# Reciprocals of the softmax row sums: computed on GpSimd and spread through a DRAM scratch instead of by TensorE

## Chip, cores and metric

The kernel runs on one core of a Trainium2 chip. The metric is the device time of one execution in microseconds; the median of several runs is compared.

## What is computed

The inputs have batch 4, 1024 queries, 1024 keys, width 512, 16 heads of 32, and 8 experts with a hidden width of 2048. The mask holds only ones in these inputs.

```python
def _L0_xattn_ref(q, k, v, mask, w_q, w_k, w_v, w_o, rel_emb):
    query = (q @ w_q.T).reshape(batch, seq_len, H, D_K).transpose(0, 2, 1, 3)
    ...
    scores = jnp.einsum('bhqd,bhkd->bhqk', query, key_) / jnp.sqrt(jnp.float32(D_K))
    scores = scores + rel_bias.transpose(2, 0, 1)[None]
    scores = jnp.where(mask, scores, -1000000000.0)
    attn = jax.nn.softmax(scores, axis=-1)
    x = jnp.einsum('bhqk,bhkd->bhqd', attn, value)
    ...
    return x @ w_o.T
...
x = x + _L0_xattn_ref(_layernorm(x, axis=-1), ctx_1024, ctx_1024, mask_Bx1xSxS2_bf1, ...)
x = x + _L0_ffn_ref(_layernorm(x, axis=-1), L0_ffn_w1, L0_ffn_b1, L0_ffn_w2, L0_ffn_b2)
```

## The kernel before

Three stages follow one another: projections, attention over 64 heads (4 batches of 16), and the expert feed-forward. In attention each head is cut into 8 tiles `t` of 128 queries: TensorE multiplies scores into PSUM, VectorE adds the bias and takes the row maximum, ScalarE takes the exponential and the row sum, TensorE transposes the probabilities three tiles later into one of three PSUM banks, and ScalarE or VectorE copies that bank out. The weighted values of a head are multiplied while the next two heads run, into one PSUM bank in which 4 chunks of 256 queries lie on 32 rows each, so that VectorE multiplies them by the reciprocal of the row sum in the third tile of the second head after. For that product the reciprocals (128 queries by 8 tiles) must be spread over the rows: VectorE takes the reciprocal, GpSimd cuts it into two f16 parts, TensorE turns them with one matmul ("sums", at `t` = 3) and spreads them with two more ("spread", at `t` = 5), and ScalarE copies the result of each out of PSUM. These two items stand in TensorE's order between transposes and scores, and in ScalarE's order between a copy and the next exponential. SyncE issues the loads of the next heads' operands, each pair of buffers when the head two before is through with them.

Of the kernel before, what the change touches and what calls it, by code (L numbers as in the profile page):

```python
# [34 lines left out]
P = 128  # L35
# [5 lines left out]
RECIP_SCALE = 1024.0  # L41
# [41 lines left out]
def project_phase(nc, s, io, scratch, keep):  # L83

    KT, TT, CH, D, NCH, QT = s.KT, s.TT, s.CH, s.D, s.NCH, s.QT
    with ExitStack() as ctx:
# [74 lines left out]
        @block.gpsimd  # L161
        def _(pool):

            ident, exchange, select = keep["ident"], keep["exchange"], keep["select"]
            pool.memset(ident[:], 0.0).then_inc(consts_ready, 1)
            pool.memset(exchange[:], 0.0).then_inc(consts_ready, 1)
            pool.memset(select[:], 0.0).then_inc(consts_ready, 1)
            pool.memset(minus_half[:], -0.5).then_inc(consts_ready, 1)
            pool.wait_ge(consts_ready, 4)
            pool.affine_select(out=ident[:], in_=ident[:], compare_op=ALU.not_equal, fill=1.0, base=0,  # L170
                               pattern=[[-1, P]], channel_multiplier=1).then_inc(consts_ready, 1)
            pool.affine_select(out=exchange[:], in_=exchange[:], compare_op=ALU.not_equal, fill=1.0,
                               base=-(P - 1), pattern=[[1, P]], channel_multiplier=1).then_inc(consts_ready, 1)


            for n, part in enumerate((HI, LO)):
                pool.wait_ge(consts_ready, 6 + n)
                pool.affine_select(out=select[:], in_=select[:], compare_op=ALU.not_equal, fill=1.0, base=-part * QT,
                                   pattern=[[-1, 2], [-2, 4], [0, s.DK]], channel_multiplier=1).then_inc(consts_ready, 1)
            pool.wait_ge(consts_ready, 8)  # L180
            pool.tensor_copy(keep["exchange_b"][:], exchange[:]).then_inc(consts_ready, 1)
            pool.tensor_copy(keep["exchange_h"][:], exchange[:]).then_inc(consts_ready, 1)

            def chunk(c):
                if later(c):
                    pool.wait_ge(x_normed, c * TT)
                pool.dma_start(x_in[:], x_rows[c]).then_inc(x_loaded, DMA)
                pool.wait_ge(moments_done, c + 1)
                settle(pool, pool_gate)
                pool.tensor_scalar(var_eps[:], moments[:, :, 1], 1.0, EPS, ALU.mult, ALU.add).then_inc(var_done, 1)  # L190
                pool.wait_ge(var_done, c + 1)
                pool.tensor_tensor(rstd[:], var_eps[:], minus_half[:], ALU.pow).then_inc(rstd_done, 1)
                if later(c):
                    pool.wait_ge(mask_read, c)
                pool.dma_start(m_in[:], mask_rows[c]).then_inc(m_loaded, DMA)

            chunk(0)
            with pool.Fori(1, NCH) as c:
                chunk(c)
# [172 lines left out]
        def _(pe):  # L372
            ident, exchange = keep["ident"], keep["exchange"]
            pe.wait_ge(consts_ready, 10)
# [253 lines left out]
def attend_phase(nc, s, io, scratch, keep):  # L628
# [16 lines left out]
    for t in range(QT):  # L645
        first_item.append(len(items))
        items += [("half", t, 0), ("half", t, 1)]
        if t == 3:
            items.append(("sums", t, 0))
        if t == 5:  # L650
            items.append(("spread", t, 0))
# [5 lines left out]
    spread_idx = items.index(("spread", 5, 0))  # L657
    sums_idx = items.index(("sums", 3, 0))

    def item_exists_at(n, idx):  # L660
        return not isinstance(n, int) or item_exists(n, idx)

    def by_act(idx):
        kind, t, h = items[idx]
        return kind != "half" or (t, h) in ACT_HALVES

    def item_exists(n, idx):
        kind, t, _ = items[idx]
        behind = 1 if kind != "half" or t < LAG else 0
        return 0 <= n - behind < NH  # L670
# [16 lines left out]
    def before_in_bank(n, idx):  # L687
# [3 lines left out]
        while True:  # L691
            m, j = back, k
            while j < 0:
                m, j = m + 1, j + PER
            if not isinstance(n, int):
# [11 lines left out]
    with ExitStack() as ctx:  # L707
# [8 lines left out]
        recip_scaled_up = sb("recip_scaled_up", [P, QT], F32)  # L716
        recip_cut = sb("recip_cut", [P, 2, 2, QT], F16)
        recip_T = sb("recip_T", [2 * QT, P], F16)
        spread = sb("spread", [P, 2, QC], F32)
# [17 lines left out]
        recip_scaled, recip_high, recip_low = sem("recip_scaled"), sem("recip_high"), sem("recip_low")  # L737
# [33 lines left out]
        def _(sp):  # L771
# [7 lines left out]

            def values_side(n, p):  # L780
# [9 lines left out]
            scores_side(1, 0)  # L790
            scores_side(1, 1)
            values_side(2, 0)
            with sp.Fori(2, NH // 2) as i:
                scores_side(i, 0)
                values_side(i * 2 - 1, 1)
                scores_side(i, 1)
                values_side(i * 2, 0)
            values_side(NH - 1, 1)
            for p in range(2):
# [4 lines left out]
        def _(pool):  # L804
# [4 lines left out]
            def cut_reciprocals(n, p):  # L809

                pool.wait_ge(recip_done, n)
                settle(pool, pool_gate)
                pool.tensor_scalar(recip_scaled_up[:], recip[:, 1 - p], RECIP_SCALE, 0.0, ALU.mult, ALU.add  # L813
                                   ).then_inc(recip_scaled, 1)
                pool.wait_ge(recip_scaled, n)
                settle(pool, pool_gate)
                pool.tensor_copy(recip_cut[:, 1 - p, HI], recip_scaled_up[:]).then_inc(recip_high, 1)
                pool.wait_ge(recip_high, n)
                pool.tensor_tensor(recip_cut[:, 1 - p, LO], recip_scaled_up[:], recip_cut[:, 1 - p, HI],
                                   ALU.subtract).then_inc(recip_low, 1)  # L820
# [14 lines left out]
            def head(i, p, masked):  # L835
                n = i * 2 + p
                for t in range(QT):
                    if masked and real(n):
                        penalties(i, p, t)
                    if t == 2 and real(n, 1):  # L840
                        cut_reciprocals(n, p)
# [12 lines left out]
        def _(dve):  # L854
            dve.sem_inc(o_ready, 1)

            def head(i, p):
                n = i * 2 + p
                for t in range(QT):
                    if t == LAG and real(n, 2):  # L860

                        dve.wait_ge(values_ready, n - 1)
                        dve.wait_ge(read_act, count(n, spread_idx - PER, "act"))
# [4 lines left out]
                        dve.scalar_tensor_tensor(out=o_head[:, p], in0=values, scalar=OUT_SCALE / RECIP_SCALE, in1=spread[:, p],  # L868
# [14 lines left out]
                    if t == 1 and real(n, 1):  # L883
                        dve.wait_ge(probs_ready, QT * n)
                        dve.reciprocal(recip[:, 1 - p], row_sum[:, 1 - p]).then_inc(recip_done, 1)  # L885
# [15 lines left out]
        def _(act):  # L901
            def head(i, p):
                n = i * 2 + p
                for t in range(QT):
# [13 lines left out]
                    for idx in range(first_item[t], PER if t == QT - 1 else first_item[t + 1]):  # L918
# [5 lines left out]
                        if kind == "half":  # L924
                            m_par = p if t >= LAG else 1 - p
                            unit = (t - LAG) % QT
                            if unit == 0 and real(n, 2):
                                act.wait_ge(values_ready, n - 1)
                            act.copy(probs_T[:, m_par, 4 * h:4 * h + 4, unit * P:(unit + 1) * P],  # L929
                                     bank.rearrange("p (k q) -> p k q", q=P)).then_inc(read_act, 1)  # L930
                        elif kind == "sums":
                            act.copy(recip_T[:], bank[0:2 * QT, 0:P]).then_inc(read_act, 1)
                        else:
                            if real(n, 2):
                                act.wait_ge(o_ready, n - 1)
                            act.copy(spread[:, 1 - p], bank[:, 0:QC]).then_inc(read_act, 1)
# [3 lines left out]
        def _(pe):  # L940
            exchange, exchange_b, exchange_h = keep["exchange"], keep["exchange_b"], keep["exchange_h"]
            select = keep["select"]
# [18 lines left out]
            def head(i, p, masked):  # L961
                n = i * 2 + p
                for t in range(QT):
# [17 lines left out]
                    for idx in range(first_item[t], PER if t == QT - 1 else first_item[t + 1]):  # L981
# [5 lines left out]
                        if kind == "half":  # L987
                            if h == 0:
                                pe.wait_ge(probs_ready, QT * n + t - LAG + 1)
                            for k in range(4):  # L990
                                kt = 4 * h + k
                                ins = pe.transpose(bank[:, k * P:(k + 1) * P],  # L992
                                                   probs[:, (t - LAG) % 4, kt * P:(kt + 1) * P], exchange[:])
                        elif kind == "sums":
                            pe.wait_ge(recip_low, n)
                            ins = pe.matmul(bank[0:2 * QT, 0:P], recip_cut[:, 1 - p].rearrange("p a u -> p (a u)"),
                                            exchange_h[:], start=True, stop=True)
                        else:
                            pe.wait_ge(read_act, count(n, sums_idx, "act"))
                            for u in range(2):  # L1000
                                ins = pe.matmul(bank[:, u * P:(u + 1) * P],
                                                select[:, u].rearrange("r c d -> r (c d)"), recip_T[:],
                                                start=True, stop=True)
# [382 lines left out]
def build(nc, io):  # L1386
# [5 lines left out]
        "o": nc.dram_tensor("o_scratch", [2, s.NH * s.DK, s.S], F16),  # L1392
        "rel": nc.dram_tensor("rel_scratch", [s.NH, s.REL], F32).ap(),
    }
    with ExitStack() as ctx:
# [6 lines left out]
            "exchange_h": sb("exchange_h", [P, P], F16),  # L1402
            "select": sb("select", [2 * s.QT, 2, 4, s.DK], F16),
# [53 lines left out]
```

## Time and profile before

| | |
|---|---|
| time, median of 3 runs | 2107.98 us (2106.82 to 2109.37) |
| the profiled execution | 2107.98 us, span 2106.4 us |
| busy share of the span | TensorE 98%, VectorE 70%, ScalarE 60%, GpSimd 12% |
| busy between 600 and 1200 us (attention) | TensorE 598.2, VectorE 532.5, ScalarE 551.2, GpSimd 115.3 us; granted clock 1.00; DMA share 0.37 |
| one head, from one "sums" matmul to the next | 800.22 to 816.12 us: 15.90 us |
| VectorE in that head | reciprocal at 813.03 us; product of the head before it at 815.44 us |
| end of attention | last reciprocal at 1319.58 us, last product at 1327.32 us |

Busy time counts matmuls, copies and other arithmetic, not the issuing of DMAs. Matmul ends are modelled, so the steps between starts tell more of TensorE than its busy share does.

### The profile page before, as it was taken

What the parts mean: (1) busy time and instruction counts of PE and PEld (TensorE: products, weight loads), DVE (VectorE), ACT (ScalarE), POOL (GpSimd) and SP (SyncE); (2) the same over time, 40 slices, a digit from 0 to 9 for tenths busy, and PEclk for the clock granted to TensorE, in tenths of its full rate; (3) what the DMA queues carried; (4) which work ended last, traced back from release to release, by engine and by line L of the source; (5) the groups of instructions that cost most, each with busy time, mean ns of one, the idle gap of its engine ahead of it and who ended that gap; (6) DMA issues with size and microseconds to landing.
All of it is one profiled execution on the core that took longest, in us unless ns stands there. A gap on an engine that the chain in (4) does not pass through costs nothing. (4 is left out here: it accounts for less than half of the span.)

```text
span 2106.4 us, 44956 instructions
## 1 busy us (share of the span) xinstructions
PE 2072.5 (98%) x14482; PEld 1164.2 (55%) x14482; DVE 1477.7 (70%) x2467; ACT 1262.6 (60%) x2199; POOL 257.3 (12%) x547
## 2 busy tenths in 40 slices
PE   8999999999999999999999999799999999999999
PEld 5455546666666666666666666444444444444444
DVE  5655538888888888888888888565455555545442
ACT  4333339999999999999999999433233232323221
POOL 1100001211221121121121121100000000000000
PEclk9999999999999999999999999899999999999999
DMA  7766574333333333433433333353333343423200
GB/s 214 201 169 171 142 212 145 109 104 116 117 104 110 123 104 106 124 106 102 128 104 103 124 109 95 131 189 122 128 117 127 117 139 105 160 103 126 80 21 20
DMA packets 261813, 259.41 MB, mean 123 GB/s; under 512 B 152272, under 2 KB 202576, under 8 KB 261712
## 3 DMA queue, kind: packets, MB, share of 16 engines
q1 hardware_dynamic: 241744, 213.62, 32.7%
q0 software_dynamic: 20032, 45.30, 7.1%
q8 instruction: 23, 0.38, 0.1%
q14 instruction: 14, 0.11, 0.0%
HBM read 216.20 MB, written 42.47 MB: 123 GB/s over the span
## 5 line engine op out<-in xcount | busy, mean ns | idle before, releaser
L879 DVE CUSTOM_DVE_ANT_0 biased<-ps_attend,skew 128x1024 f32<-128x1024 f32 x512 | 624.2, 1220 | 117.7 <-PE ps_attend L975 98.0
L916 ACT ACTIVATE probs<-biased,neg_max 128x1024 f32<-128x1024 f32 x512 | 588.1, 1149 | 71.0 <-DVE neg_max L879 53.2
L992 PE MATMUL ps_attend<-exchange,probs 128*128 128x128 f32 x4096 | 553.3, 275 | 4.6 <-ACT probs_T L929 1.1
L992 PEld LDWEIGHTS ps_attend<-exchange,probs 128*128 128x128 f32 x4096 | 472.7, 141 | 138.6 <-ACT probs_T L929 29.7
L1175 ACT ACTIVATE hidden<-ps_feed,b1T 128x512 f32<-128x512 f32 x128 | 88.0, 687 | 506.5 <-PE ps_feed L1347 506.4
L1347 PE MATMUL ps_feed<-xT,w_cut 128*128 128x512 f16 x1536 | 349.8, 379 | 1.4 <-DVE xT L1237 1.4
L1357 PE MATMUL ps_feed<-w_cut,h_cut 128*128 128x512 f16 x1536 | 350.9, 379 | 0.0
L929 ACT COPY probs_T<-ps_attend 128x512 f32<-128x512 f32 x576 | 321.1, 568 | 15.2 <-PE ps_attend L992 15.2
L975 PE MATMUL ps_attend<-k_parts,q_parts 128*128 128x512 f16 x1024 | 310.0, 385 | 4.4 <-issue 3.6
L895 DVE COPY probs_T<-ps_attend 128x512 f32<-128x512 f32 x448 | 304.3, 679 | 1.3 <-PE ps_attend L992 1.2
L955 PE MATMUL ps_attend<-probs_T,v_head 128*32 128x256 f32 x4096 | 273.7, 385 | 0.6 <-DVE o_head L868 0.6
L1269 DVE CAST h_cut<-hidden 128x512 f16<-128x512 f32 x128 | 54.5, 425 | 298.6 <-ACT hidden L1175 298.6
L1347 PEld LDWEIGHTS ps_feed<-xT,w_cut 128*128 128x128 f16 x1536 | 150.2, 98 | 182.8 <-DVE xT L1237 1.8
L1357 PEld LDWEIGHTS ps_feed<-w_cut,h_cut 128*128 128x128 f16 x1536 | 150.2, 98 | 178.3 <-DVE h_cut L1271 0.5
L955 PEld LDWEIGHTS ps_attend<-probs_T,v_head 128*32 128x32 f32 x4096 | 107.1, 109 | 87.5 <-issue 43.1
L975 PEld LDWEIGHTS ps_attend<-k_parts,q_parts 128*128 128x128 f16 x1024 | 69.2, 97 | 122.5 <-issue 107.6
L239 ACT ACTIVATE qk_cut<-ps_project 128x512 f16<-128x512 f32 x64 | 37.9, 597 | 126.6 <-PE ps_project L436 118.5
L325 DVE SCALAR_TENSOR_TENSOR qk_cut<-ps_project,qk_cut 128x512 f16<-128x512 f32 x64 | 43.6, 687 | 83.9 <-ACT qk_cut L239 83.7
L813 POOL TENSOR_SCALAR recip_scaled_up<-recip 128x8 f32<-128x8 f32 x64 | 12.4, 193 | 714.0 <-DVE recip L885 714.0
L597 POOL DMA_DIRECT2D o_scratch<-o_cut x128 | 90.1, 704 | 45.2 <-POOL o_cut L594 42.3
L916 ACT ACTIVATION_READ_ACCUMULATOR probs<-biased,neg_max 128x1 f32 x512 | 95.4, 186 | 0.0
L1323 PE MATMUL ps_feed<-woT,o_in 128*128 128x512 f16 x384 | 90.6, 388 | 3.3 <-PEq L707 2.4
(92 smaller groups left out, 1554.4 us busy)
## 6 DMA issues: line engine op xcount, KB each, us to landing
weights_in<-in_w SPq DMA_DIRECT2D x128, 512.0 KB, 4.2
skew<-rel_scratch SPq DMA_DIRECT2D x64, 960.0 KB, 4.7
q_parts<-q_scratch SPq DMA_DIRECT2D x128, 128.0 KB, 2.6
k_parts<-k_scratch SPq DMA_DIRECT2D x128, 128.0 KB, 2.8
c_in<-in_ctx SPq DMA_DIRECT2D x8, 1024.0 KB, 6.1
x_in<-in_x POOLq DMA_DIRECT2D x8, 1024.0 KB, 7.9
k_scratch<-qk_cut SPq DMA_DIRECT2D x32, 256.0 KB, 3.2
v_scratch<-v_out SPq DMA_DIRECT2D x32, 256.0 KB, 4.1
```

The lines of the kernel that those rows point to most:

```text
L597: pool.dma_start(bass.AP(scratch["o"], part * s.T * s.D + m * s.DK * s.S, [[QC, 4], [s.S, s.DK], [1, QC]]), o_cut[:, p, part]).then_inc(ke ...
L879: dve.tensor_tensor_reduce(out=biased[:, t % 4], in0=ps[:, 2 * (t % 2):2 * (t % 2) + 2].rearrange("p b k -> p (b k)"), in1=skew[:, p, at:a ...
L895: dve.tensor_copy(probs_T[:, m_par, 4 * h:4 * h + 4, unit * P:(unit + 1) * P], ps[:, 4 + idx % T_BANKS].rearrange("p (k q) -> p k q", q=P) ...
L916: act.activation(probs[:, unit % 4], biased[:, unit % 4], ACT.Exp, bias=neg_max[:, col:col + 1], scale=-1.0, accum_out=row_sum[:, par, uni ...
L929: act.copy(probs_T[:, m_par, 4 * h:4 * h + 4, unit * P:(unit + 1) * P], bank.rearrange("p (k q) -> p k q", q=P)).then_inc(read_act, 1)
L955: ins = pe.matmul(values[c * DK:(c + 1) * DK], v_head[:, par, kt], probs_T[:, par, kt, c * QC:(c + 1) * QC], start=(kt == 0), stop=(kt == ...
L975: ins = pe.matmul(bank, q_parts[:, p, t * P:(t + 1) * P], k_parts[:, p, k * 512:(k + 1) * 512], start=True, stop=not masked)
L992: ins = pe.transpose(bank[:, k * P:(k + 1) * P], probs[:, (t - LAG) % 4, kt * P:(kt + 1) * P], exchange[:])
L1175: act.activation(hidden[:, f % 4], ps[:, 4 + f % 2], ACT.Gelu_apprx_tanh, bias=bias, scale=1 / WEIGHT_SCALE).then_inc(gelu_done, 1)
L1323: ins = pe.matmul(ps[:, 6 + t % 2], o_in[:, a, kt, t * P:(t + 1) * P], woT[:, b, kt], start=(n == 0), stop=(n == len(steps) - 1))
L1347: ins = pe.matmul(ps[:, 4 + f % 2], w1c[:, f // 2, a, kt, (f % 2) * P:(f % 2 + 1) * P], xT[:, b, kt], start=(n == 0), stop=(n == len(steps ...
L1357: ins = pe.matmul(ps[:, t], h_cut[:, f % 4, a, t * P:(t + 1) * P], w2c[:, f // 2, b, f % 2], start=(f == 0 and n == 0), stop=(f == FT - 1 ...
```

## The change

The reciprocal is taken by GpSimd, as the row sum to the power of -1, in the place where it cut the reciprocals into parts; VectorE's reciprocal and the f16 parts are gone. SyncE stores the 128x8 result into a DRAM scratch in the order of the queries, waits for it, and loads it back as 4 chunks of 256, each repeated over 32 rows. The product of VectorE reads it with each block of 128 reversed, as the transposes reverse the queries, and waits for that load. The "sums" and "spread" items leave TensorE's and ScalarE's order; their places in the turn of the banks stay empty. The constants that only they needed are gone too.

```diff
--- before.py
+++ after.py
...
@@ -645,29 +637,22 @@
     for t in range(QT):
         first_item.append(len(items))
         items += [("half", t, 0), ("half", t, 1)]
-        if t == 3:
-            items.append(("sums", t, 0))
-        if t == 5:
-            items.append(("spread", t, 0))
+        if t in (3, 5):
+            items.append(("hole", t, 0))
     PER = len(items)
     T_BANKS = 3
     assert PER % T_BANKS == 0
     ACT_HALVES = {(t, 0) for t in range(QT)} | {(3, 1)}
 
-    spread_idx = items.index(("spread", 5, 0))
-    sums_idx = items.index(("sums", 3, 0))
-
     def item_exists_at(n, idx):
-        return not isinstance(n, int) or item_exists(n, idx)
+        return items[idx][0] == "half" and (not isinstance(n, int) or item_exists(n, idx))
 
     def by_act(idx):
-        kind, t, h = items[idx]
-        return kind != "half" or (t, h) in ACT_HALVES
+        return items[idx][1:] in ACT_HALVES
 
     def item_exists(n, idx):
         kind, t, _ = items[idx]
-        behind = 1 if kind != "half" or t < LAG else 0
-        return 0 <= n - behind < NH
+        return kind == "half" and 0 <= n - (1 if t < LAG else 0) < NH
 
     def count(n, idx, engine=None):
 
@@ -692,6 +677,9 @@
             m, j = back, k
             while j < 0:
                 m, j = m + 1, j + PER
+            if items[j][0] == "hole":
+                k -= T_BANKS
+                continue
             if not isinstance(n, int):
                 return k
             if n - m < 0:
@@ -713,10 +701,8 @@
         probs = sb("probs", [P, 4, S], F32)
         row_sum = sb("row_sum", [P, 2, QT], F32)
         recip = sb("recip", [P, 2, QT], F32)
-        recip_scaled_up = sb("recip_scaled_up", [P, QT], F32)
-        recip_cut = sb("recip_cut", [P, 2, 2, QT], F16)
-        recip_T = sb("recip_T", [2 * QT, P], F16)
-        spread = sb("spread", [P, 2, QC], F32)
+        minus_one = sb("minus_one", [P, QT], F32)
+        spread = sb("spread", [P, 2, 2, P], F32)
         probs_T = sb("probs_T", [P, 2, QT, S], F32)
         o_head = keep["o_head"]
         mask_u = sb("mask_u", [P, 2, S], U8)
@@ -734,7 +720,8 @@
         item_ready = sem("item_ready")
         read_act, read_dve = sem("read_act"), sem("read_dve")
         recip_done = sem("recip_done")
-        recip_scaled, recip_high, recip_low = sem("recip_scaled"), sem("recip_high"), sem("recip_low")
+        minus_one_ready, recip_stored = sem("minus_one_ready"), sem("recip_stored")
+        spread_loaded = pair("spread_in")
         values_ready = sem("values_ready")
 
         o_ready = keep["o_ready"]
@@ -777,6 +764,17 @@
                 sp.wait_ge(bias_done, QT * n - QT)
                 load_skew(sp, s, scratch, keep, n, p)
 
+            def normaliser(n, i, p):
+
+                sp.wait_ge(recip_done, n + 1)
+                if later(i):
+                    sp.wait_ge(o_ready, n)
+                sp.dma_start(bass.AP(scratch["recip"], p * S, [[1, P], [P, QT]]), recip[:, p],
+                             allow_slow_non_contiguous=True).then_inc(recip_stored, DMA)
+                sp.wait_ge(recip_stored, (n + 1) * DMA)
+                sp.dma_start(spread[:, p], bass.AP(scratch["recip"], p * S, [[QC, CHUNKS], [0, DK], [1, QC]])
+                             ).then_inc(spread_loaded[p], DMA)
+
             def values_side(n, p):
 
                 sp.wait_ge(values_ready, n - 1)
@@ -788,14 +786,20 @@
             for k in range(s.STAGES):
                 load_weight_pair(sp, s, io, keep, 0, k)
             scores_side(1, 0)
+            normaliser(0, 0, 0)
             scores_side(1, 1)
             values_side(2, 0)
+            normaliser(1, 0, 1)
             with sp.Fori(2, NH // 2) as i:
                 scores_side(i, 0)
                 values_side(i * 2 - 1, 1)
+                normaliser(i * 2 - 2, i - 1, 0)
                 scores_side(i, 1)
                 values_side(i * 2, 0)
+                normaliser(i * 2 - 1, i - 1, 1)
             values_side(NH - 1, 1)
+            for p in range(2):
+                normaliser(NH - 2 + p, NH // 2 - 1, p)
             for p in range(2):
                 sp.wait_ge(o_stored[p], s.H * DMA)
             load_attention(sp, s, scratch, keep, 0, keep["o_first_loaded"])
@@ -806,18 +810,16 @@
             all_kept = pool.value_load(keep["all_kept"][0:1, 0:1])
             pool.sem_inc(o_low, 1)
 
-            def cut_reciprocals(n, p):
-
-                pool.wait_ge(recip_done, n)
+            pool.memset(minus_one[:], -1.0).then_inc(minus_one_ready, 1)
+            pool.wait_ge(minus_one_ready, 1)
+
+            def reciprocals(n, p):
+
+                pool.wait_ge(probs_ready, QT * n)
+                if real(n, 3):
+                    pool.wait_ge(recip_stored, (n - 2) * DMA)
                 settle(pool, pool_gate)
-                pool.tensor_scalar(recip_scaled_up[:], recip[:, 1 - p], RECIP_SCALE, 0.0, ALU.mult, ALU.add
-                                   ).then_inc(recip_scaled, 1)
-                pool.wait_ge(recip_scaled, n)
-                settle(pool, pool_gate)
-                pool.tensor_copy(recip_cut[:, 1 - p, HI], recip_scaled_up[:]).then_inc(recip_high, 1)
-                pool.wait_ge(recip_high, n)
-                pool.tensor_tensor(recip_cut[:, 1 - p, LO], recip_scaled_up[:], recip_cut[:, 1 - p, HI],
-                                   ALU.subtract).then_inc(recip_low, 1)
+                pool.tensor_tensor(recip[:, 1 - p], row_sum[:, 1 - p], minus_one[:], ALU.pow).then_inc(recip_done, 1)
 
             def penalties(i, p, t):
                 n = i * 2 + p
@@ -838,7 +840,7 @@
                     if masked and real(n):
                         penalties(i, p, t)
                     if t == 2 and real(n, 1):
-                        cut_reciprocals(n, p)
+                        reciprocals(n, p)
                     if t == 5 and real(n, 2) and real(n):
 
                         cut_and_store_head(pool, s, scratch, keep, n - 2, p)
@@ -860,12 +862,13 @@
                     if t == LAG and real(n, 2):
 
                         dve.wait_ge(values_ready, n - 1)
-                        dve.wait_ge(read_act, count(n, spread_idx - PER, "act"))
+                        dve.wait_ge(spread_loaded[p], i * DMA)
                         if real(n):
                             dve.wait_ge(o_low, n - 1)
                         else:
                             dve.wait_ge(o_low, n - 2)
-                        dve.scalar_tensor_tensor(out=o_head[:, p], in0=values, scalar=OUT_SCALE / RECIP_SCALE, in1=spread[:, p],
+                        dve.scalar_tensor_tensor(out=o_head[:, p].rearrange("p (u q) -> p u q", q=P), in0=values.rearrange("p (u q) -> p u q", q=P),
+                                                 scalar=OUT_SCALE, in1=spread[:, p, :, ::-1],
                                                  op0=ALU.mult, op1=ALU.mult).then_inc(o_ready, 1)
                     if real(n):
                         if t == 0:
@@ -880,9 +883,6 @@
                             out=biased[:, t % 4], in0=ps[:, 2 * (t % 2):2 * (t % 2) + 2].rearrange("p b k -> p (b k)"),
                             in1=skew[:, p, at:at + S], scale=-1 / SCORE_SCALE, scalar=3e38, op0=ALU.add, op1=ALU.min,
                             accum_out=neg_max[:, col:col + 1]).then_inc(bias_done, 1)
-                    if t == 1 and real(n, 1):
-                        dve.wait_ge(probs_ready, QT * n)
-                        dve.reciprocal(recip[:, 1 - p], row_sum[:, 1 - p]).then_inc(recip_done, 1)
                     for idx in range(first_item[t], PER if t == QT - 1 else first_item[t + 1]):
                         kind, _, h = items[idx]
                         if by_act(idx) or not item_exists_at(n, idx):
@@ -921,25 +921,17 @@
                             continue
                         bank = ps[:, 4 + idx % T_BANKS]
                         act.wait_ge(item_ready, count(n, idx))
-                        if kind == "half":
-                            m_par = p if t >= LAG else 1 - p
-                            unit = (t - LAG) % QT
-                            if unit == 0 and real(n, 2):
-                                act.wait_ge(values_ready, n - 1)
-                            act.copy(probs_T[:, m_par, 4 * h:4 * h + 4, unit * P:(unit + 1) * P],
-                                     bank.rearrange("p (k q) -> p k q", q=P)).then_inc(read_act, 1)
-                        elif kind == "sums":
-                            act.copy(recip_T[:], bank[0:2 * QT, 0:P]).then_inc(read_act, 1)
-                        else:
-                            if real(n, 2):
-                                act.wait_ge(o_ready, n - 1)
-                            act.copy(spread[:, 1 - p], bank[:, 0:QC]).then_inc(read_act, 1)
+                        m_par = p if t >= LAG else 1 - p
+                        unit = (t - LAG) % QT
+                        if unit == 0 and real(n, 2):
+                            act.wait_ge(values_ready, n - 1)
+                        act.copy(probs_T[:, m_par, 4 * h:4 * h + 4, unit * P:(unit + 1) * P],
+                                 bank.rearrange("p (k q) -> p k q", q=P)).then_inc(read_act, 1)
             loops(act, head, True)
 
         @block.tensor
         def _(pe):
-            exchange, exchange_b, exchange_h = keep["exchange"], keep["exchange_b"], keep["exchange_h"]
-            select = keep["select"]
+            exchange, exchange_b = keep["exchange"], keep["exchange_b"]
             all_kept = pe.value_load(keep["all_kept"][0:1, 0:1])
 
             def weighted_values(i_of, par, n, kt):
@@ -984,23 +976,12 @@
                             continue
                         bank = ps[:, 4 + idx % T_BANKS]
                         wait_read(pe, n, idx)
-                        if kind == "half":
-                            if h == 0:
-                                pe.wait_ge(probs_ready, QT * n + t - LAG + 1)
-                            for k in range(4):
-                                kt = 4 * h + k
-                                ins = pe.transpose(bank[:, k * P:(k + 1) * P],
-                                                   probs[:, (t - LAG) % 4, kt * P:(kt + 1) * P], exchange[:])
-                        elif kind == "sums":
-                            pe.wait_ge(recip_low, n)
-                            ins = pe.matmul(bank[0:2 * QT, 0:P], recip_cut[:, 1 - p].rearrange("p a u -> p (a u)"),
-                                            exchange_h[:], start=True, stop=True)
-                        else:
-                            pe.wait_ge(read_act, count(n, sums_idx, "act"))
-                            for u in range(2):
-                                ins = pe.matmul(bank[:, u * P:(u + 1) * P],
-                                                select[:, u].rearrange("r c d -> r (c d)"), recip_T[:],
-                                                start=True, stop=True)
+                        if h == 0:
+                            pe.wait_ge(probs_ready, QT * n + t - LAG + 1)
+                        for k in range(4):
+                            kt = 4 * h + k
+                            ins = pe.transpose(bank[:, k * P:(k + 1) * P],
+                                               probs[:, (t - LAG) % 4, kt * P:(kt + 1) * P], exchange[:])
                         ins.then_inc(item_ready, 1)
                     if t in VALUES_NEXT and real(n, 1):
                         for kt in VALUES_NEXT[t]:
@@ -1390,6 +1371,7 @@
         "k": nc.dram_tensor("k_scratch", [s.NH * s.DK, 2, s.S], F16),
         "v": nc.dram_tensor("v_scratch", [s.NH, s.S, s.DK], F32),
         "o": nc.dram_tensor("o_scratch", [2, s.NH * s.DK, s.S], F16),
+        "recip": nc.dram_tensor("recip_scratch", [2, s.S], F32),
         "rel": nc.dram_tensor("rel_scratch", [s.NH, s.REL], F32).ap(),
     }
     with ExitStack() as ctx:
...
```

## Rows read from the trace of the kernel before

**Rows 1.** Timeline of 800 to 806 us: start, duration (us), engine, line, work.
```profile
800.22 0.22 PE L996 MATMUL ps_attend<-exchange_h,recip_cut 128*16 128x128 f16 x1
800.38 0.60 PE L975 MATMUL ps_attend<-k_parts,q_parts 128*128 128x512 f16 x2
...
804.39 0.28 PE L1001 MATMUL ps_attend<-recip_T,select 16*128 16x128 f16 x2
...
804.60 0.60 PE L975 MATMUL ps_attend<-k_parts,q_parts 128*128 128x512 f16 x2
804.71 0.37 ACT L936 COPY spread<-ps_attend 128x256 f32<-128x256 f32 x1
...
805.15 1.15 ACT L916 ACTIVATE probs<-biased,neg_max 128x1024 f32<-128x1024 f32 x1
```

**Rows 2.** Waits, 600 to 1200 us: total us, times, longest.
```profile
PEld ps_attend L992 <- ACT probs_T L929: 15.7, 38, 0.4
```

**Rows 3.** DMA issues of the page: KB each, us to landing.
```profile
k_parts<-k_scratch SPq DMA_DIRECT2D x128, 128.0 KB, 2.8
v_scratch<-v_out SPq DMA_DIRECT2D x32, 256.0 KB, 4.1
```

More of the change, by code:

```diff
@@ L40 @@
 WEIGHT_SCALE = 64.0
-RECIP_SCALE = 1024.0
 OUT_SCALE = 16.0
@@ L162, in _ @@
         def _(pool):
-            ident, exchange, select = keep["ident"], keep["exchange"], keep["select"]
+            ident, exchange = keep["ident"], keep["exchange"]
             pool.memset(ident[:], 0.0).then_inc(consts_ready, 1)
             pool.memset(exchange[:], 0.0).then_inc(consts_ready, 1)
-            pool.memset(select[:], 0.0).then_inc(consts_ready, 1)
             pool.memset(minus_half[:], -0.5).then_inc(consts_ready, 1)
-            pool.wait_ge(consts_ready, 4)
+            pool.wait_ge(consts_ready, 3)
             pool.affine_select(out=ident[:], in_=ident[:], compare_op=ALU.not_equal, fill=1.0, base=0,
@@ L173, in _ @@
                                base=-(P - 1), pattern=[[1, P]], channel_multiplier=1).then_inc(consts_ready, 1)
[L176 to L180, printed above, removed]
+            pool.wait_ge(consts_ready, 5)
             pool.tensor_copy(keep["exchange_b"][:], exchange[:]).then_inc(consts_ready, 1)
-            pool.tensor_copy(keep["exchange_h"][:], exchange[:]).then_inc(consts_ready, 1)
             def chunk(c):
@@ L373, in _ @@
             ident, exchange = keep["ident"], keep["exchange"]
-            pe.wait_ge(consts_ready, 10)
+            pe.wait_ge(consts_ready, 6)
             def banks_free(n, low):
@@ L1401, in build @@
             "exchange_b": sb("exchange_b", [P, P], BF16),
-            "exchange_h": sb("exchange_h", [P, P], F16),
-            "select": sb("select", [2 * s.QT, 2, 4, s.DK], F16),
             "woT": sb("woT", [P, 2, s.KT, s.D], F16),
```

## The prediction

> In the attention stage TensorE sets the pace: it runs its matmuls in order, almost without a break, and one head takes it 15.90 us, 64 times over. It stops only shortly, where a transpose waits for a bank that ScalarE or VectorE has yet to copy out: 15.7 us over 38 heads for ScalarE's copy, 0.41 us in each [rows 2]. That wait sits right behind the place where ScalarE also has the spread copy to do.
>
> The change takes three matmuls off TensorE. From their starts to those of the next scores matmul they hold it for 0.16 and 0.21 us, 0.37 us a head [rows 1]; over 64 heads that is 24 us. It also takes the spread copy off ScalarE, which held back the next exponential by 0.44 us [rows 1], and the smaller copy of the sums. ScalarE then runs ahead by more than TensorE does, so part of the 0.41 us wait [rows 2] should go as well; I count about a third, 0.13 us a head or 8 us in all.
>
> What is added is off the path. The reciprocal moves to GpSimd, which is idle there. The store has 1024 pieces of 4 bytes; as a bound, a store of 2048 small pieces lands in 4.1 us, and the load should be like that of the keys, 2.8 us [rows 3], so some 7 us, with one more for GpSimd. The product uses the result more than one head, 18 us, later. SyncE waits in this time, but its next loads are not due before the head ends. Only behind the last head can the round trip show, 1 to 2 us. Sum: 24 + 8 - 1, about 31 us less.
>
> The strongest way to the other side is that the store of 4-byte pieces takes 12 us or more, so that SyncE issues the next head's loads late and TensorE waits some 0.8 us a head for its operands: about 2135 us.
>
> I predict 2077 us, with a range of 2055 to 2094 us; faster 0.88, the same 0.05, slower 0.07.

## The result and the profile after

The kernel became slower: 2280.2 us median (2278.82 to 2280.29) against 2108.64 us, a ratio of 1.0818 with an interval of 1.0804 to 1.0832, about 172 us. The profiled execution has a span of 2276.7 us. The projections and the feed-forward are as long as before: behind the last product of the attention stage 778.5 us are left, and 779.1 us were left before. The time lies in attention, where the median step from one product of the reciprocals to the next went from 15.90 to 18.59 us.

The two rows that answer to [rows 3], from the DMA part of the page after (KB each, us to landing), show that the load and the store that the prediction took as bounds did not change much:

```profile
k_parts<-k_scratch SPq DMA_DIRECT2D x128, 128.0 KB, 3.1
...
v_scratch<-v_out SPq DMA_DIRECT2D x32, 256.0 KB, 4.3
```

What did change is SyncE. Its own waits between 600 and 1200 us (engine, line, what it waited for: us in total, times, longest), of the kernel before:

```profile
SPq L569 <- PE ps_attend L975: 311.3, 38, 8.3
SPq L582 <- PE ps_attend L955: 136.4, 38, 3.6
```

and the same view after:

```profile
SPq L775 <- DMA recip_scratch<-recip: 350.6, 27, 14.5
SPq L574 <- PE ps_attend L947: 3.1, 4, 1.0
```

Before, SyncE spent 448 of 600 us waiting for TensorE, so it ran behind the computation. After, it hardly waits for TensorE at all (3.1 us); it waits for its own store of 4 KB, 13.0 us each time that the view holds. The timeline of SyncE after (start, duration in us, line, transfer) shows one round:

```profile
802.89 0.53 SPq L772 DMA_DIRECT2D recip_scratch<-recip  x1
817.18 0.58 SPq L775 DMA_DIRECT2D spread<-recip_scratch  x1
818.08 0.53 SPq L561 DMA_DIRECT2D q_parts<-q_scratch  x1
...
820.81 0.44 SPq L569 DMA_DIRECT2D skew<-rel_scratch  x1
821.45 0.37 SPq L574 DMA_DIRECT2D v_head<-v_scratch  x1
821.92 0.53 SPq L772 DMA_DIRECT2D recip_scratch<-recip  x1
835.36 0.58 SPq L775 DMA_DIRECT2D spread<-recip_scratch  x1
```

From the store (L772) to the load that waits for it (L775) 14.3 us pass here, 13.54 us in the median of 64; the load, the next head's loads and the next store follow with hardly a wait, in some 5.0 us. That is a round of 18.56 us in the median, and 64 rounds that are 2.66 us longer than a head before make 170 us.

The wait is not for the transfer engines. The DMA view of 808 to 817 us after (all packets of the stretch, then those of each queue, with MB and share of the 16 engines) has no packet of the queue q1, on which SyncE issues, and little of any other, while SyncE still waits:

```profile
DMA packets 38, 0.04 MB, mean 5 GB/s; under 512 B 28, under 2 KB 28, under 8 KB 38
...
q0 software_dynamic: 38, 0.04, 14.7%
```

The records of the store's 1024 packets take about 9 ns each and end by 807.43 us; its semaphore rises from 811.37 to 817.17 us. So the writes were handed over early and confirmed late. The Trainium skill (page "DMA: Bandwidth & Descriptors", section "Anatomy of one DMA — SWDGE (gpsimd) path"), which speaks there of transfers that GpSimd issues, says that a transfer's semaphore waits until its last byte is confirmed in the target memory, and that this delay can be surprisingly long for HBM. The trace agrees for this store of SyncE, but not with the size: the page counts the confirmation within a fixed cost of about 2 us, and here some 10 us pass from the last packet to the full count.

In the same stretch the compute engines stall too. Rows of the timeline after:

```profile
810.25 1.04 PE L983 MATMUL ps_attend<-exchange,probs 128*128 128x128 f32 x8
...
813.97 0.59 ACT L928 COPY probs_T<-ps_attend 128x512 f32<-128x512 f32 x1 [2.05 <-PE ps_attend L983]
...
814.64 0.69 DVE L895 COPY probs_T<-ps_attend 128x512 f32<-128x512 f32 x1 [2.34 <-PE ps_attend L983]
...
817.43 1.23 DVE L882 CUSTOM_DVE_ANT_0 biased<-ps_attend,skew 128x1024 f32<-128x1024 f32 x1 [2.10 <-remote]
```

The transposes that started at 810.25 us have records that end by 811.3 us, but ScalarE and VectorE copy their banks out only at 813.97 and 814.64 us; VectorE's next bias starts at 817.43 us, when the store has just landed. Ends of matmuls are modelled, but the trace also records when semaphores rise: TensorE's rise at 813.95 and 814.62 us for these two banks, and for the scores that started at 812.22 us only at 817.17 us, while VectorE's rises at 815.35 us for its copy that ends at 815.33 us. TensorE's next matmuls had already started at 811.22 us, so it is its signals that come late.

Between 600 and 1200 us the granted clock was 0.97 and not 1.00 as before. It is not what the loss needs: in the last experiment below 91 us were lost with a granted clock of 1.00 in that stretch.

Two theories follow. A: SyncE's wait makes its round longer than a head, and the spread load and all other loads come at its pace. B: the draining writes hold up everything else, landings and signals, whether anyone waits for the store or not.

### The profile page after: what moved, and what is told of

Same layout as the page of the kernel before. It is cut to its first block, busy times and chain, and to the rows that moved or that the text cites. A ratio compares the mean times of both kernels' runs of the same rounds, so it can differ in the third digit from the quotient of the medians.

```text
span 2276.7 us, 44025 instructions
## 1 busy us (share of the span) xinstructions
PE 2091.0 (92%) x14290; PEld 1162.0 (51%) x14290; DVE 1473.9 (65%) x2403; ACT 1236.7 (54%) x2071; POOL 327.4 (14%) x416
## 4 chain that ended last, share of the span: by engine, by line
PE 40%; DMA 26%; issue 9%; SPq 8%; ACT 1%; DVE 1%; another core or an unknown queue 1%; POOL 0%; DVEq 0%; ACTq 0%; POOLq 0%
DMA recip_scratch<-recip 24%; PE ps_feed L1328 15%; PE ps_feed L1338 14%; PE ps_feed L1304 4%; PE ps_attend L983 3%; SPq L563 2%; SPq L561 2%; PE ps_attend L947 2%; PE ps_attend L967 2%; SPq L775 1%; SPq L569 1%; SPq L574 1%; ACT probs L916 1%; PE ps_feed L1316 1%; DMA spread<-recip_scratch 1%
## 5 line engine op out<-in xcount | busy, mean ns | idle before, releaser
L983 PE MATMUL ps_attend<-exchange,probs 128*128 128x128 f32 x4096 | 581.4, 280 | 125.4 <-ACT probs_T L928 110.9
L967 PE MATMUL ps_attend<-k_parts,q_parts 128*128 128x512 f16 x1024 | 313.3, 388 | 14.3 <-DVE neg_max L882 7.2
L947 PE MATMUL ps_attend<-probs_T,v_head 128*32 128x256 f32 x4096 | 283.5, 396 | 11.6 <-DVE o_head L870 11.5
L822 POOL TENSOR_TENSOR recip<-row_sum,minus_one 128x8 f32<-128x8 f32 x64 | 106.4, 1662 | 750.6 <-DMA o_scratch<-o_cut 526.1
L967 PEld LDWEIGHTS ps_attend<-k_parts,q_parts 128*128 128x128 f16 x1024 | 79.1, 98 | 130.7 <-issue 91.9
```

The source lines that it names most:

```text
L822: pool.tensor_tensor(recip[:, 1 - p], row_sum[:, 1 - p], minus_one[:], ALU.pow).then_inc(recip_done, 1)
L947: ins = pe.matmul(values[c * DK:(c + 1) * DK], v_head[:, par, kt], probs_T[:, par, kt, c * QC:(c + 1) * QC], start=(kt == 0), stop=(kt == ...
L967: ins = pe.matmul(bank, q_parts[:, p, t * P:(t + 1) * P], k_parts[:, p, k * 512:(k + 1) * 512], start=True, stop=not masked)
L983: ins = pe.transpose(bank[:, k * P:(k + 1) * P], probs[:, (t - LAG) % 4, kt * P:(kt + 1) * P], exchange[:])
```

## The experiments

### The store made, but not waited for

```diff
+                if isinstance(n, int) and n < 2:
+                    sp.dma_start(bass.AP(scratch["recip_kept"], p * S, [[1, P], [P, QT]]), recip[:, p],
+                                 allow_slow_non_contiguous=True).then_inc(recip_first, DMA)
+                    sp.wait_ge(recip_first, (n + 1) * DMA)
                 sp.dma_start(bass.AP(scratch["recip"], p * S, [[1, P], [P, QT]]), recip[:, p],
-                             allow_slow_non_contiguous=True).then_inc(recip_stored, DMA)
-                sp.wait_ge(recip_stored, (n + 1) * DMA)
-                sp.dma_start(spread[:, p], bass.AP(scratch["recip"], p * S, [[QC, CHUNKS], [0, DK], [1, QC]])
+                             allow_slow_non_contiguous=True).then_inc(recip_stored[p], DMA)
+                sp.dma_start(spread[:, p], bass.AP(scratch["recip_kept"], p * S, [[QC, CHUNKS], [0, DK], [1, QC]])
```

> The store of 1024 pieces of 4 bytes is made for every head as before, but nothing on SyncE waits for it: the load reads a copy that was stored once, in the first two heads. Left out: later heads are scaled by the reciprocals of the first two. Theory A (the cost is SyncE's wait of 13.5 us for the store, which makes its round 18.5 us long and the spread load late): the time falls to 2060 to 2095 us, a head takes about 15.4 us. Theory B (the cost is what the 10 us in which the 4-byte writes drain does to everything else: landings of other transfers and signals from TensorE to ScalarE and VectorE come microseconds late): the store still drains once a head, so the time stays above 2180 us. In between, both have a share.

Measured: 2187.02 us in the median of four runs that lie far apart (2177.02 to 2210.26), ratio 1.0414 (1.0356 to 1.0472) to the kernel before: about 80 us slower than before, 93 us faster than the change. SyncE follows TensorE again:

```profile
SPq L561 <- PE ps_attend L972: 205.6, 30, 8.7
SPq L574 <- PE ps_attend L952: 129.3, 37, 4.4
```

Neither theory alone: the kernel stays some 80 us slower with nothing on SyncE waiting for the stores of the later heads, so B is real, and the wait is needed for the rest. Not all of it is B's. In the profiled run, which is 69 us longer than before, about 20 us lie ahead of the second product, where SyncE waits for the two stores that are made once; 47 us lie between the second product and the last.

The steps from product to product are uneven here, many near 15.8 us and others 17 to 19 us, and the long ones are those with a late signal: of 61 heads, in the 24 of up to 15.95 us no bias of VectorE waited longer than 1.1 us, and in the 22 of over 16.45 us the longest wait is 2.5 us in the median and 4.07 us at most. In that last case the scores started at 920.29 us, and TensorE's semaphore for them rose at 924.26 us.

### The same 4 KB in 128 pieces of 32 bytes

```diff
-                sp.dma_start(bass.AP(scratch["recip"], p * S, [[1, P], [P, QT]]), recip[:, p],
+                sp.dma_start(bass.AP(scratch["recip"], p * S, [[QT, P], [1, QT]]), recip[:, p],
```

> Only the layout of the store changes: each partition writes its 8 values in one piece of 32 bytes, 128 pieces in place of 1024; SyncE waits for it and loads as after the change. Left out: the order of the queries, so that values meet reciprocals of other queries. If the small pieces are the cause, by A or B, the store lands in 2 to 4 us and the kernel takes 2060 to 2090 us, which is then what taking the three matmuls and two copies away is worth. Theory C (the store is late since it stands in the queue behind the load of the bias, 960 KB, and of the values): the store still takes over 8 us and the kernel over 2200 us.

Measured: 2106.26 us, ratio 0.9995 (0.9986 to 1.0005): the time of the kernel before. The store takes 2.14 us from its issue to the load's. So the small pieces are the cause of the whole loss, and the store's place in the queue (theory C) is not. But the expected gain of 17 to 47 us isn't there either: taking three matmuls and two copies away was worth 1 us together with what the change adds, which the interval does not tell from nothing. The trace says where it went. TensorE's timeline of the kernel before, at the "spread" matmuls, from the scores of the sixth tile to the values:

```profile
802.98 0.60 PE L975 MATMUL ps_attend<-k_parts,q_parts 128*128 128x512 f16 x2
803.42 1.04 PE L992 MATMUL ps_attend<-exchange,probs 128*128 128x128 f32 x8
...
805.04 1.31 PE L992 MATMUL ps_attend<-exchange,probs 128*128 128x128 f32 x8
806.28 1.07 PE L955 MATMUL ps_attend<-probs_T,v_head 128*32 128x256 f32 x16
```

and of this experiment, in the same place, with no such matmuls:

```profile
818.49 0.60 PE L967 MATMUL ps_attend<-k_parts,q_parts 128*128 128x512 f16 x2
818.93 1.04 PE L983 MATMUL ps_attend<-exchange,probs 128*128 128x128 f32 x8
819.81 0.59 PE L967 MATMUL ps_attend<-k_parts,q_parts 128*128 128x512 f16 x2
820.24 0.63 PE L983 MATMUL ps_attend<-exchange,probs 128*128 128x128 f32 x4
821.21 0.66 PE L983 MATMUL ps_attend<-exchange,probs 128*128 128x128 f32 x4 [0.34 <-DVE probs_T L895]
821.79 1.07 PE L947 MATMUL ps_attend<-probs_T,v_head 128*32 128x256 f32 x16
```

From scores to values it is 806.28 - 802.98 = 3.30 us and 821.79 - 818.49 = 3.30 us. The second half of the transposes needs a bank that VectorE copies out after its bias, and the bias follows from the scores at the start of the stretch; the two spread matmuls of [rows 1] ran in the time that TensorE would have waited for that copy. At the "sums" matmul the like stretch, from the scores of the fourth tile to the next values, fell from 801.97 - 798.81 = 3.16 us to 817.49 - 814.40 = 3.09 us, and that is all that a head gained.

The wait of [rows 2] is not where the prediction put it, right behind the spread copy (804.71 us in [rows 1]). Before, it ends at 800.90 us, behind two other copies of ScalarE:

```profile
800.28 1.05 ACT L929 COPY probs_T<-ps_attend 128x512 f32<-128x512 f32 x2
800.90 0.91 PEld L992 LDWEIGHTS ps_attend<-exchange,probs 128*128 128x128 f32 x8 [0.41 <-ACT probs_T L929]
```

In this experiment the same wait is longer, and a second one stands where the spread matmuls were:

```profile
816.41 0.90 PEld L983 LDWEIGHTS ps_attend<-exchange,probs 128*128 128x128 f32 x8 [0.60 <-ACT probs_T L928]
820.21 0.42 PEld L983 LDWEIGHTS ps_attend<-exchange,probs 128*128 128x128 f32 x4 [0.30 <-ACT probs_T L928]
```

The waits between 600 and 1200 us, of the kernel before, beside the one of [rows 2]:

```profile
ACT probs L916 <- DVE neg_max L879: 29.0, 76, 0.5
PEld ps_attend L992 <- DVE probs_T L895: 10.6, 37, 0.3
```

and of this experiment:

```profile
ACT probs L916 <- DVE neg_max L882: 48.4, 114, 0.5
PEld ps_attend L983 <- ACT probs_T L928: 34.0, 75, 0.6
...
PEld ps_attend L983 <- DVE probs_T L895: 21.5, 37, 0.6
```

The waits of the transposes for ScalarE and VectorE did not shrink, they grew, from 15.7 and 10.6 us to 34.0 and 21.5 us; and ScalarE, rid of the spread copy, waits more for VectorE's maximum than before (48.4 us, 114 times; before 29.0 us, 76 times). A head takes 15.83 us instead of 15.90.

### The 4-byte pieces 64 bytes apart

```diff
-                sp.dma_start(bass.AP(scratch["recip"], p * S, [[1, P], [P, QT]]), recip[:, p],
+                sp.dma_start(bass.AP(scratch["recip_wide"], p * S * 16, [[16, P], [P * 16, QT]]), recip[:, p],
```

> 1024 pieces of 4 bytes again, waited for, but each written 64 bytes from the next (64 KB in place of 4 KB); the load reads a copy that was stored once, in the first two heads. Left out: later heads are scaled by the reciprocals of the first two. If the writes hold each other up because they fall close together, the store takes under 7 us and the kernel under 2150 us. If every 4-byte write has its price of about 10 ns wherever it goes, the store stays at 12 to 15 us and the kernel at 2250 to 2300 us.

Measured: 2114.86 us in a single run. It is still 1024 pieces of 4 bytes, and SyncE waits for them, but the store lands in 3.1 us:

```profile
recip_wide<-recip SPq DMA_DIRECT2D x64, 4.0 KB, 3.1
```

So the number and the size of the pieces alone don't make 13.5 us; that they fall close together is needed.

### The same 4 KB in 512 pieces of 8 bytes

```diff
-                sp.dma_start(bass.AP(scratch["recip"], p * S, [[1, P], [P, QT]]), recip[:, p],
-                             allow_slow_non_contiguous=True).then_inc(recip_stored, DMA)
+                sp.dma_start(bass.AP(scratch["recip"], p * S, [[2, P], [2 * P, QT // 2], [1, 2]]),
+                             recip[:, p].rearrange("p (a b) -> p a b", b=2),
+                             allow_slow_non_contiguous=True).then_inc(recip_stored, DMA)
```

> The same 4 KB in 512 pieces of 8 bytes, waited for and read back. Left out: the order of the queries within the head. If the price is by the piece, the time from issuing the store to issuing the load falls from 13.5 to 8 or 9 us, SyncE's round to about 13.5 us, below a head's 15.4 us; by A the kernel then takes 2065 to 2100 us, by B (signals still held for half as long) 2110 to 2200 us. If the price is by the byte or by the queue, it stays at 13 us and 2280 us.

Measured: 2110.64 us in a single run; the store takes 4.5 us, not the 8 or 9 us of a price by the piece, nor the 13 us of a price by the byte. Half as many pieces, twice as large, took a third of the time.

```profile
recip_scratch<-recip SPq DMA_DIRECT2D x64, 4.0 KB, 4.5
```

### Neighbours again, but spread over 64 KB

```diff
-                sp.dma_start(bass.AP(scratch["recip_wide"], p * S * 16, [[16, P], [P * 16, QT]]), recip[:, p],
+                sp.dma_start(bass.AP(scratch["recip_wide"], p * S * 16, [[1, P], [2048, QT]]), recip[:, p],
```

(The lines before are those of the pitch of 64 bytes.)

> 1024 pieces of 4 bytes over the same 64 KB as with the pitch of 64 bytes, but 128 pieces are neighbours again: eight runs of 512 bytes, 8 KB apart; waited for, and the load reads a copy that was stored once. Left out: later heads are scaled by the reciprocals of the first two. If a 4-byte write is slow because its neighbours fall next to it, the store takes 10 to 15 us again and the kernel over 2200 us. If it is the 4 KB into which all 1024 fell, the store takes 3 to 5 us and the kernel 2105 to 2125 us.

Measured: 3550.92 us in a single run, with a mean granted clock of 0.81. The store takes 32.7 us in the median, far over the 10 to 15 us expected of neighbours. Two rows of SyncE's timeline:

```profile
1209.54 0.53 SPq L777 DMA_DIRECT2D recip_wide<-recip  x1
1242.18 0.58 SPq L780 DMA_DIRECT2D spread<-recip_scratch  x1
```

Against the run with the pitch of 64 bytes, whose store took 3.1 us, only the distance between neighbours changed, from 64 bytes to 4. So the wider extent does not help; neighbours 4 bytes apart are the cause. Why runs 8 KB apart are worse than runs that follow one another stays open: it was not tried at other distances.

### SyncE held as long, without 4-byte writes

```diff
+                for again in range(5):
+                    sp.dma_start(bass.AP(scratch["recip"], p * S, [[QT, P], [1, QT]]), recip[:, p],
+                                 allow_slow_non_contiguous=True).then_inc(recip_again[again], DMA)
+                    sp.wait_ge(recip_again[again], (n + 1) * DMA)
                 sp.dma_start(bass.AP(scratch["recip"], p * S, [[QT, P], [1, QT]]), recip[:, p],
```

(The store in 32-byte pieces, six times instead of once.)

> The store in 128 pieces of 32 bytes, of which one took 2.1 us from issue to the load's issue, is made six times in a row, each waited for, so that SyncE is held about 12.8 us a head with no 4-byte writes at all. Left out: the order of the queries. Theory A, SyncE's round alone sets the pace: 12.8 us and 5.0 us for its other issues make a round of 17.8 us, 2.0 us a head over 15.8, and the kernel takes 2200 to 2250 us. If only the draining writes cost time (theory B alone), it takes 2100 to 2120 us.

Measured: 2198.05 us, ratio 1.0437 (1.0417 to 1.0457), 91 us over before and just under what theory A expected. SyncE is held 12.0 us in the median instead of the 12.8 expected, and its round is 16.99 us, where a head took 15.83 us with the same store made once. In the profiled runs of these two kernels, 88 us apart, the mean step from product to product is 16.96 us and 15.62 us, which makes 84 us over 63 steps. SyncE's waits between 600 and 1200 us are for its own stores alone, none for TensorE; most of them are these:

```profile
SPq L774 <- DMA recip_scratch<-recip: 265.6, 140, 5.9
```

VectorE now waits for the spread load:

```profile
DVE o_head L875 <- DMA spread<-recip_scratch: 42.9, 18, 3.0
```

So a wait of this length on SyncE makes the kernel slower by itself, with no 4-byte writes that drain.

## Why the prediction was wrong

- **The outcome.** Forecast were 2077 us (2055 to 2094) and a chance of 0.88 for faster; measured were 2280.2 us, 8.2% slower. The cause is the store of the reciprocals into DRAM: 1024 pieces of 4 bytes, each beside the next. With the same 4 KB in 128 pieces of 32 bytes, and nothing else changed, the kernel took 2106.26 us, the time of before.
- **The step that failed first: the price of the store.** The forecast took a store of 2048 small pieces that landed in 4.1 us as a bound for 1024 pieces of 4 bytes. That store's pieces have 128 bytes. The store of the change took 13.5 us from its issue to the load that waits for it. Number and size of the pieces alone were not the reason: 1024 pieces of 4 bytes that lie 64 bytes apart took 3.1 us (kernel 2114.86 us), 512 pieces of 8 bytes side by side 4.5 us (2110.64 us), and 4-byte neighbours in eight runs 8 KB apart, over the same 64 KB as the pieces 64 bytes apart, 32.7 us (3550.92 us). The bound came from a row that differed in the very thing that mattered.
- **The step that failed with it: SyncE's wait as free.** The forecast held that SyncE may wait for the store, as its next loads aren't due before the head ends. With stores of 2 to 4.5 us that is what the runs show (2106 to 2115 us). With 13.5 us of waiting and 5.0 us of other issues SyncE's round is 18.56 us, longer than a head of 15.90 us, and then it sets the pace: its waits for TensorE fell from 448 to 3 us in 600 us. With SyncE held 12.0 us a head by six stores of 32-byte pieces the kernel took 2198.05 us, so the wait costs time by itself. The round alone, 2.66 us over a head, times 64, makes 170 of the 172 us.
- **What the forecast did not think of: writes that drain hold up others.** With the 4-byte store made for each head but waited for by SyncE in the first two heads alone, the kernel still took 2187.02 us, 80 us over before; in its profiled run 47 of 69 us lie in the later heads. In the trace of the change a copy of ScalarE starts 2.05 us, and one of VectorE 2.34 us, after the engine was ready: their transposes started at 810.25 us, and TensorE's semaphore rose for them at 813.95 and 814.62 us. While SyncE's round sets the pace, part of these stalls falls into time that the engines would wait anyway, so this cost and the round's share are not to be added.
- **The other side was named, but its price was too small.** The forecast's sentence on the slow side was this very mechanism, a store of 12 us or more and late loads, at 0.8 us a head and 2135 us. It was 2.7 us a head: the whole excess of SyncE's round shows in each head.
- **The gain was mis-sized too.** Forecast were 24 us for three matmuls taken off TensorE and 8 us for its waits on ScalarE. With the cheap store the kernel took 0.9995 of the time before (0.9986 to 1.0005), so at most some 3 us. The forecast held that TensorE sets the pace since it runs almost without a break, and took each step between starts of its matmuls as a gain. But the small matmuls stood right ahead of transposes that wait for a bank. From the scores of one tile to the values behind the transposes it took 3.30 us with the two spread matmuls and 3.30 us without; around the third matmul the like stretch fell from 3.16 to 3.09 us. TensorE, VectorE and ScalarE wait for each other around three banks; ScalarE's freed time turned into waits for VectorE's maximum (29.0 to 48.4 us in 600 us). The 8 us rested on a wait of 0.41 us that the forecast put right behind the spread copy; it ends at 800.90 us, and that copy starts at 804.71 us. With the copy gone TensorE's waits for ScalarE grew from 15.7 to 34.0 us in 600 us. A head fell from 15.90 to 15.83 us.
- **What held.** The reciprocal on GpSimd was off the path: 1.66 us instead of the one microsecond expected, with no price that the cheap store would show.
- **What stays open.** Why neighbouring 4-byte writes are slow in the memory, and by which way the draining writes delay TensorE's signals, no run here tells.

## What to carry to other kernels

Look at where the pieces of a store fall, not only at how many there are: 4 KB written as neighbours of 4 bytes took 13.5 us where pieces of 32 bytes took 2.1 us, and a row of a store with larger pieces is no bound for it. Before an engine that issues transfers is made to wait, add its waits and issues to one round and compare that with the step of the loop; here the round was longer, and all of the excess showed. And work is a gain only if the engine does not wait right behind it: compare the stretch from the last free-running instruction to the one behind the next wait, not the busy share.

## What was not expected of the hardware

A store's packets can be through long before it lands: in the changed kernel they end by 807.43 us and the full count comes at 817.17 us, with SyncE's queue q1 idle in between. Other transfers suffer while such a store drains: the packets of 4096 bytes with which GpSimd stores a head took 0.71 us in the mean between 600 and 1200 us, and 0.21 us before and with the store in 32-byte pieces. With the store made and not waited for, the bias load of 960 KB landed in 6.1 us instead of 4.7 us in the median of those whose landing the trace tells. The Trainium skill (page "DMA: Bandwidth & Descriptors", section "Queues, rings and completion order") says that a semaphore's increment lands only after every earlier write of the same transfer engine, across its queues. An increment that comes as late stands in the trace: the load of the values was issued at 802.40 us, just before the store, its packets end at 807.05 us, and its last recorded increment comes at 814.90 us. Which earlier writes of its transfer engine this increment waited for the trace does not tell, so no run here shows that the rule is the reason.
